# First relation pass of a four-block GNN: TensorE picks each fifth tile from tile 80 on, in 40 buffers, not each sixth from tile 120 on, in 34

## The edit

EVERY goes from 6 to 5 and FROM from 120 to 80, so 141 tiles are picked, not 111, and 641 are gathered in the first pass, not 671. The gather ring has 16 buffers (was 18), the picked tiles 40 (was 34). Where picking goes on, the gather buffers are numbered without gaps, so that 16 of them serve 20 tiles in a row (before, 15 of 18 served 18 tiles). The source list of the second pass is loaded over the first's once the first pass's relay is through; the planning numbers the buffers with more small iotas. ScalarE's copies are interleaved with its scaling of the weights, as the first picks now come before it. `LEAD` stays at 8, so relay, at tile t, frees the buffer of tile t - 8 (was t - 10).

```diff
-EVERY, FROM = 6, 120
+EVERY, FROM = 5, 80
...
-    NG, NGX = 18, 34
+    NG, NGX = 16, 40
...
+    SETS = NG // (EVERY - 1)
...
+    def buffer(t):
+        i, k = divmod(t - FROM, EVERY)
+        if i < 0:
+            return t % NG
+        return NG + i % NGX if k == 0 else (EVERY - 1) * (i % SETS) + k - 1
...
-        index = carve([P, 2, T], I32)
+        index = carve([P, T], I32)
...
-        def landings(which, t):
-            n = len([u for u in by_gather if u % NG == t % NG]) if which else 0
-            return n + len([u for u in (range(t + 1) if which else by_gather) if u <= t and u % NG == t % NG])
-
         def tiles_of(which):
             return range(T) if which else by_gather
 
-        released = [[t for t in tiles_of(which) if t >= NG] for which in range(2)]
+        def slot(which, t):
+            return (t + 1) % NG if which else buffer(t)
+
+        landings, follows = [{}, {}], [{}, {}]
+        per_slot = [0] * NG
+        for which in range(2):
+            user = {}
+            for t in tiles_of(which):
+                s = slot(which, t)
+                per_slot[s] += 1
+                landings[which][t] = per_slot[s]
+                if s in user:
+                    follows[which][t] = user[s]
+                user[s] = t
+        released = [sorted(f.values()) for f in follows]
...
-            e.dma_start(index[:, :, :], scr_i).then_inc(list_in, 16)
+            e.dma_start(index[:, :], scr_i[:, 0, :]).then_inc(list_in, 16)
...
                     u = t + LEAD - NG
-                    if u >= 0 and u + NG in tiles_of(which):
+                    if u in released[which]:
...
                     if t in tiles_of(which):
-                        e.wait_ge(gathered[t % NG], 16 * landings(which, t))
+                        e.wait_ge(gathered[slot(which, t)], 16 * landings[which][t])
...
             relay(0)
+            e.dma_start(index[:, :], scr_i[:, 1, :]).then_inc(list_in, 16)
...
                 if which:
                     e.wait_ge(scattered, JA)
+                    e.wait_ge(list_in, 96)
                 for t in tiles_of(which):
-                    if t >= NG:
-                        e.wait_ge(slot_free[which], released[which].index(t) + 1)
+                    if t in follows[which]:
+                        e.wait_ge(slot_free[which], released[which].index(follows[which][t]) + 1)
                     e.indirect_dma_start(
-                        gath[:, (t + which) % NG, 0:2 * D], None, table,
-                        bass.IndirectOffsetOnAxis(ap=index[:, which, t:t + 1].bitcast(U32), axis=0)).then_inc(gathered[t % NG], 16)
+                        gath[:, slot(which, t), 0:2 * D], None, table,
+                        bass.IndirectOffsetOnAxis(ap=index[:, t:t + 1].bitcast(U32), axis=0)).then_inc(gathered[slot(which, t)], 16)
...
+            def copies(j0, j1):
+                for i, t in enumerate(by_pe):
+                    if j0 <= t - 2 < j1:
+                        e.wait_ge(part_summed, PARTS * (i + 1))
+                        if i == NEARLY - NG:
+                            e.wait_ge(late_ones, 1)
+                        if i >= NGX:
+                            e.wait_ge(scattered, by_pe[i - NGX] + JA - T + 1)
+                        e.activation(gath[:, NG + i % NGX, 0:2 * D], bank[6 + i % 2][:, 0:2 * D], ACT.Copy).then_inc(copied, 1)
+                        if i + 2 < NPE:
+                            source_row(i + 2)
...
+            copies(0, REGS + 41 + RR)
             e.wait_ge(w_low, RR)
             e.activation(w2p[:, 0, :, :, :], w2_r[:, :, :, :], ACT.Identity, scale=scales[:, 0, 2:3]).then_inc(w_high, 1)
+            copies(REGS + 41 + RR, REGS + 56 + RR + HB * RR)
             e.wait_ge(w_low, RR + HB * RR)
-            e.wait_ge(late_ones, 1)
-            for i in range(NPE):
...
+            copies(REGS + 56 + RR + HB * RR, JA)
...
                 if q < PARTS and 0 <= i < NPE:
+                    if i == 0 and q == 0:
+                        e.wait_ge(square_sum, SUMMED["R2"])
                     if q == 0:
                         e.wait_ge(source_in[i % 2], 16 * (i // 2 + 1))
```

More of the change, by code:

```diff
@@ L77, in gnn_stack @@
     ROUND = EVERY * NGX
-    BUFS = FROM + -(-(TB * P - FROM) // ROUND) * ROUND
-    assert FROM % EVERY == 0 and NG % EVERY == 0 and BUFS % NG == 0 and ROUND >= JA - T + 2
+    FULLS = -(-(TB * P - FROM) // ROUND)
+    SETS = NG // (EVERY - 1)
+    BUFS = FROM + FULLS * ROUND
+    assert FROM % EVERY == 0 and FROM % NG == 0 and NG % (EVERY - 1) == 0 and NGX % SETS == 0 and ROUND >= JA - T + 2
+    def buffer(t):
[3 more added lines that the diff above has]
+        return NG + i % NGX if k == 0 else (EVERY - 1) * (i % SETS) + k - 1
     assert T < 1 << BUF_LOG2
@@ L800, in _ @@
                 e.memset(weight[:, k:k + 1], float(NWIN ** k)).then_inc(weight_set, 1)
-            e.iota(buf_row[:, :], pattern=[[0, BUFS // NG], [1 << BUF_LOG2, NG]], base=0, channel_multiplier=0,
+            e.iota(buf_row[:, 0:BUFS // NG * NG], pattern=[[0, BUFS // NG], [1 << BUF_LOG2, NG]], base=0, channel_multiplier=0,
                    allow_small_or_imprecise_dtypes=True).then_inc(own_pool, 1)
@@ L804, in _ @@
             late = buf_row[:, FROM:BUFS].rearrange("a (c i s) -> a c i s", i=NGX, s=EVERY)[:, :, :, 0]
-            e.iota(late, pattern=[[0, (BUFS - FROM) // ROUND], [1 << BUF_LOG2, NGX]], base=NG << BUF_LOG2, channel_multiplier=0,
+            e.iota(late, pattern=[[0, FULLS], [1 << BUF_LOG2, NGX]], base=NG << BUF_LOG2, channel_multiplier=0,
                    allow_small_or_imprecise_dtypes=True).then_inc(own_pool, 1)
-            e.wait_ge(own_pool, 2)
+            for k in range(1, EVERY):
+                late = buf_row[:, FROM:BUFS].rearrange("a (c i s) -> a c i s", i=SETS, s=EVERY)[:, :, :, k]
+                e.iota(late, pattern=[[0, (BUFS - FROM) // (EVERY * SETS)], [(EVERY - 1) << BUF_LOG2, SETS]],
+                       base=(k - 1) << BUF_LOG2, channel_multiplier=0,
+                       allow_small_or_imprecise_dtypes=True).then_inc(own_pool, 1)
+            e.wait_ge(own_pool, 1 + EVERY)
             e.dma_start(scr_b.rearrange("(a n) -> a n", a=1), buf_row[:, :]).then_inc(buffers_out, 16)
@@ L866, in _ @@
                 if i:
-                    e.wait_ge(own_pool, 3 + i)
+                    e.wait_ge(own_pool, 2 + EVERY + i)
                 e.tensor_tensor(fold[:, 0:n], half[:, 0:n], half[:, n:2 * n], ALU.add).then_inc(own_pool, 1)
                 half = fold[:, 0:n]
-            e.wait_ge(own_pool, 6)
+            e.wait_ge(own_pool, 5 + EVERY)
             for k in range(WPG):
```

## What the kernel has to compute

```python
def rgcn_layer(x, src, dst, etype, W, W_root, b, num_rels):
    N = x.shape[0]
    do = W.shape[-1]
    h = jnp.einsum('ni,rio->rno', x, W)
    msg = h[etype, src]
    seg = dst * num_rels + etype
    sums = jax.ops.segment_sum(msg, seg, num_segments=N * num_rels)
    cnt = jax.ops.segment_sum(jnp.ones(msg.shape[0], x.dtype), seg, num_segments=N * num_rels)
    mean = sums / jnp.maximum(cnt, 1.0)[:, None]
    agg = mean.reshape(N, num_rels, do).sum(axis=1)
    return agg + x @ W_root + b
...
h = rgcn_layer(x, src, dst, edge_type, W1, root1, b1, 8)     # 128 -> 256 features
h = jax.nn.relu(h)
return rgcn_layer(h, src, dst, edge_type, W2, root2, b2, 8)  # 256 -> 128 features
```

## Where the time went without the edit

| what | value |
|---|---|
| time, median of 3 runs | 3526.02 us (3524.95 to 3535.61) |
| the profiled execution | 3521.85 us, span 3520.0 us, mean granted TensorE clock 0.726 |
| TensorE busy | 2012.8 us (57%) |
| VectorE busy | 1943.1 us (55%) |
| GpSimd busy | 1480.1 us (42%) |
| ScalarE busy | 452.3 us (13%) |
| indirect gathers, both passes | 1453, 1391.3 us busy, 964.8 us idle ahead of them |
| first pass | from about 880 to about 2020 us |

### One profiled run, no edit

One profiled execution on the slowest core, in us unless ns is written; L12 is line 12 of the kernel. 1 busy time (PEld: TensorE's weight loads), 2 busy tenths in 40 slices (PEclk: granted clock), 3 DMA queues, 4 the chain that ended last, 5 costly groups with the idle time before them and its releaser, 6 DMA issues.

```text
span 3520.0 us, 58937 instructions
## 1 busy us (share of the span) xinstructions
PE 2012.8 (57%) x13009; PEld 1192.4 (34%) x13009; DVE 1943.1 (55%) x7043; ACT 452.3 (13%) x979; POOL 1480.1 (42%) x1553
## 2 busy tenths in 40 slices
PE   3777799898146677767753499233333333333337
PEld 1333454444124455545531177111111111111116
DVE  6999868951346666666654466333333333333335
ACT  2555411112100000000000045000000000000003
POOL 2000000001466665565655411556665656655652
PEclk8999899999558999999975599555555555555557
DMA  3455400511112222222221111111111111111110
GB/s 69 113 119 125 108 1 1 182 52 42 51 43 58 68 67 66 67 66 65 68 51 40 33 61 73 56 42 43 44 42 43 43 42 42 43 42 43 42 43 23
DMA packets 187668, 204.32 MB, mean 58 GB/s; under 512 B 110588, under 2 KB 155277, under 8 KB 187234
## 3 DMA queue, kind: packets, MB, share of 16 engines
q0 software_dynamic: 46560, 95.32, 10.6%
q1 hardware_dynamic: 120918, 85.48, 8.9%
q10 hardware_dynamic: 19884, 19.74, 2.2%
HBM read 141.49 MB, written 39.29 MB: 51 GB/s over the span
## 4 chain that ended last, share of the span: by engine, by line
PE 40%; issue 30%; DVE 21%; another core or an unknown queue 2%; SPq 2%; ACT 2%; DVEq 1%; DMA 1%; POOL 1%; ACTq 1%; POOLq 0%
PE banks L684 16%; PE banks L659 8%; DVE hi_hot L1334 6%; DVE adj L1655 4%; PE banks L574 3%; PE banks L589 3%; PE banks L728 2%; DVE lo_hot L1342 2%; PE banks L740 2%; DVE deg_in L1502 2%; DVE zT L1638 1%; PE banks L780 1%; DVE hot L1629 1%; DVEq L1653 1%
## 5 line engine op out<-in xcount | busy, mean ns | idle before, releaser
L850 POOL DMA_INDIRECT adj<-table,adj x1453 | 1391.3, 958 | 964.8 <-SPq L461 604.8
L684 PE MATMUL banks<-adj,hot 128*128 x3908 | 779.2, 268 | 1134.5 <-issue 812.9
L1655 DVE TENSOR_TENSOR adj<-adj,banks 128x129 f32 x1954 | 564.0, 289 | 1244.8 <-PE banks L684 889.5
L684 PEld LDWEIGHTS banks<-adj,hot 128*128 128x128 f16 x3908 | 403.0, 103 | 1514.9 <-issue 1419.9
L659 PE MATMUL banks<-split,zT 128*128 128x256 f16 x2775 | 435.9, 293 | 165.8 <-DVE zT L1638 90.4
L1629 DVE TENSOR_SCALAR hot<-adj 128x128 f16<-128x128 f16 x1954 | 510.5, 262 | 1.5
L659 PEld LDWEIGHTS banks<-split,zT 128*128 128x128 f16 x2775 | 255.9, 104 | 225.6 <-DVE zT L1638 69.9
L546 PE MATMUL banks<-hi_hot,lo_hot 128*128 128x400 f16 x977 | 248.5, 380 | 99.0 <-DVE hi_hot L1334 59.9
L1638 DVE TENSOR_TENSOR zT<-zT,blocks 128x640 f16<-128x640 f16 x555 | 268.9, 484 | 0.0
L1334 DVE TENSOR_SCALAR hi_hot<-iota,zT 128x400 f16<-128x400 f16 x977 | 251.9, 321 | 19.6 <-PE banks L546 19.4
L589 PE MATMUL banks<-adj,split 128*128 128x512 f16 (+1 forms) x1078 | 216.4, 359 | 0.0
(11 more groups left out here) (256 smaller groups left out, 1598.8 us busy)
## 6 DMA issues: line engine op xcount, KB each, us to landing
adj<-table,adj POOLq DMA_INDIRECT x1453
adj_copy<-adj SPq DMA_DIRECT2D x24, 800.0 KB, 3.9
zT<-scr_sources ACTq DMA_DIRECT2D x111, 160.0 KB
adj<-adj_copy SPq DMA_DIRECT2D x6, 2176.0 KB, 15.9
table<-adj SPq DMA_DIRECT2D x25, 512.0 KB, 2.6
adj<-adj_copy SPq DMA_DIRECT2D x1, 3072.0 KB, 10.4
adj<-adj_copy SPq DMA_DIRECT2D x3, 1024.0 KB, 15.4
table<-split SPq DMA_DIRECT2D x6, 256.0 KB, 2.3
```

What stands on the lines that cost most here:

```text
L684: m = e.matmul(bank[j % NSUM][:, 0:b - a], hot[:, j % NHOT, :], edge[:, a:b], start=(q == 0), stop=(q == 1), skip_group_check=True)
L850: e.indirect_dma_start(gath[:, (t + which) % NG, 0:2 * D], None, table, bass.IndirectOffsetOnAxis(ap=index[:, which, t:t + 1].bitcast(U32) ...
L1655: e.tensor_tensor(a, a, bank[j % NSUM][:, 0:D + 1], ALU.add).then_inc(accumulated, 1)
```

## On the chip

Slower: a run takes 2.2% more time than it did.

The changed kernel takes 3603.43 us (median of 8 runs, 3600.47 to 3604.94), beside 3525.12 us for the kernel before (8 runs, 3515.84 to 3535.61): a ratio of 1.0223, 95% interval 1.0209 to 1.0237. It is slower by 78 us and lies above the top of the forecast's range (3568 us).

A forecast was written before the change was run, and what follows sets the result against it. The limit while picking was to pass from gathers to TensorE, leaving 671 steps unchanged; picking 39 steps sooner (-7 us) and four fewer gathers in the last stretch (-7 us) sum to -14 us: 3512 us, range 3473 to 3568 us.

The forecast's parts named there:

- the price of a step while TensorE picks: First pass, long picking stretch: 1.04 us of gathers, TensorE 1.11 or about 1.09 us a step, so 671 steps stay as they are.
- the wait that it put down to landings: Picking stretch: TensorE's weight loads for the scatter idle 24.8 us in 250 us, 0.11 us a step, mostly for landings.
- a sixth of the picking work: Picking stretch: picking in each step rather than five of six adds a sixth of 5 x 158 ns, 0.13 us.
- the waits for the selection and for the copy: Picking stretch before the change: TensorE's weight loads idle 19.7 us for the selection and 20.8 us for the copy.
- The granted clock: Picking stretch: if it rises with the denser work, a step takes about 1.09 us, not 1.11 us.
- the last pick: First pass: placed at step 785 of 977, after which gathers alone set the pace.
- The way to a slower end: Every lead loses a step; if each of 141 picks stalls 0.4 us longer, 3568 us; chance of slower 0.36.
- three leads: Picking: selection two steps ahead of its use, copy awaited in the very next step, source row due sooner.
- The lead of the gathers: Gathers running 12 tiles ahead, not 8, may shorten the last stretch further; no size given.
- the last stretch: First pass after the last pick: gathers alone set the pace, 30 in 50 us; 4 fewer gathers give -7 us.
- The smaller ring and its numbering: Rival from the experiments, not the forecast: the ring of gather buffers costs the time, 3598 to 3608 us; no chance given.
- More work on TensorE: Rival from the experiments, not the forecast: added picking work costs the time, 3598 to 3608 us at first; no chance given.

## Afterwards

### Why the prediction was wrong

The main cause: the spacing of the picks also sets, by the expression `EVERY // 2`, how many steps ahead VectorE makes the selection that TensorE multiplies, and the change from 6 to 5 cut that lead from three steps to two. With the lead alone put back to three in the changed kernel, the time fell from 3603.4 to 3520.2 us; with the lead cut to two in the kernel before, and nothing else, it rose from 3518.8 to 3615.4 us.

- **What failed: the price of a step while TensorE picks.** The forecast let the limit pass from the gathers to TensorE. It took TensorE's step without the wait that it put down to landings (0.98 us), added a sixth of the picking work (0.13 us), arrived at 1.11 or, with a higher clock, 1.09 us, and kept the waits for the selection and for the copy as they were. Measured was 1.24 us. Over 704 steps the 0.15 us make 106 us, more than the 91 us between the forecast (3512 us) and the time. The waits did not stay: in 250 us TensorE's weight loads waited 37.3 us for the selection, not 19.7, and 26.7 us for the copy, not 20.8; for one step that is 0.18 us, not 0.09, and 0.13 us, not 0.09, together 0.14 us more.
- **The work itself was priced about right.** With the lead at three a step of the changed kernel took 1.14 us; with the copy awaited later and the source row fetched sooner as well, 1.07 us, and 3479.4 us in all. The granted clock did rise, from 0.92 to 0.97 in the picking stretch.
- **Two readings of the forecast.** It put the 24.8 us in 250 us ahead of the scatter's weight loads down mostly to landings. By the trace 16.5 of them stood in the one step of six that picks nothing, and with the lead cut to two in the kernel before they stayed (16.3 of 20.8 us), though GpSimd then waited longer for buffers (100.5 us, not 72.6). So the wait went with the free step, which the change fills (6.9 us are left); that it was for landings is not shown. And the last pick lies at step 778, not 785, which hardly changes the sum.
- **The way to a slower end was named, but not its size or its chance.** The forecast said that three leads would lose a step each (the selection's, the copy's and the source row's), put 0.4 us on each pick and so 3568 us, and gave slower 0.36. Against the 1.09 us a step that it forecast, a pick of five steps cost 5 x 0.15 = 0.75 us more. It also put one price on the three leads together; they are not alike. The wait for the copy was worth 14 to 20 us when moved alone, the selection's lead 78 to 83 us.
- **Why one step matters so much.** A wait between engines that both run in order closes a loop: TensorE's part needs VectorE's selection, which stands behind the sum of an earlier step, which needs TensorE's scatter. An undelayed turn in the changed kernel took 1.97 us from scatter to scatter (to VectorE's sum 0.50, to its selection 0.37, to TensorE's pick 0.54, to its scatter 0.56). With a lead of two it has to fit into two steps, which at the 1.04 us that the gathers would allow (an estimate: 1.63 us a gather, 0.64 gathers a step) are 2.08 us: hardly anything is left for a late signal, and a late one passes into the time (the next turn took 3.64 us). Three steps are 3.12 us and can swallow a delay of 1.15 us. That the step takes the same 1.24 us with a lead of two at both spacings is shown (also in the kernel before with the lead cut); that late signals make up the whole difference between 0.98 us (half of 1.97) and 1.24 us is an inference, and why some come late stays open.
- **The whole stretch bears the loop out.** In steps 80 to 719 of the changed kernel two steps took 1.90 us at least, 2.20 us in the median and 2.48 us in the mean; VectorE stood waiting ahead of 382 sums, and 82 of them started more than 1 us after their scatter. With the lead at three such late sums were no rarer (124 of 227), and the step was shorter all the same. A delay also comes back at the lead's distance. In each eighth step, where the kernel has TensorE load eight registers, the scatter followed the one before it after 1.54 us in the mean, and two steps later after 1.51 us, beside 1.07 to 1.21 us in the other six. With the lead at three the loading step took 1.55 us and the second one after it 1.03 us; the third took 1.21 us, beside 0.96 to 1.10 us in the rest.
- **The lead of the gathers.** The forecast said that their running 12 tiles ahead, not 8, might shorten the last stretch further. It did not: 30 gathers in 50 us, before and after. The stretch fell by 9.2 us, close to the 7 us for four gathers fewer.
- **Rivals.** The smaller ring and its numbering: with the spacing put back to each sixth tile from tile 120, in the new numbering, the kernel took 3514.8 us, no slower than the kernel before beside it (3519.4 us). More work on TensorE: the same work ran in 3479.4 us once the hand-overs were wider.

The Trainium skill, "Perfetto Trace Analysis", section "Optimization Strategy", says to find the gaps of the engine in question and what ends them, and that the same gap repeating can mean that too few buffers are there. The first half agrees with this case: the gap to follow was the 37.3 us that TensorE's weight loads waited for the selection. The second is not what happened here: with three steps of lead the time fell from 3603.4 to 3520.2 us with no buffer added, as the order of VectorE's program, not room, held the selection back.

### What to carry to other kernels

When a constant is changed, look for every expression that is made from it: here one integer division turned a lead of three into two and decided the result. A lead between two in-order engines has to cover the whole loop, signal times included, at the step time that is aimed at: read the loop off a timeline and divide it by that step time (here 1.97 us by 1.04 us, two steps with nothing to spare). When two engines wait for each other by turns and neither is busy all the time, try one more step of lead early; here it was worth 78 to 83 us.

### What was not expected of the hardware

Two things. The cadence of the gathers did not follow how far ahead they may be issued: 30 or 31 in 50 us in the last stretch, at 8 tiles and at 12. And a signal from TensorE's scatter to VectorE took longer and varied more than the scatter's slices of 0.35 and 0.38 us say: 0.50 us from start to start where all was well, 1.92 us in a turn shortly after, so that adding up slices gives a loop that is too short and hides what the lead has to absorb.
